# Score products and row maxima moved three to four slots later, and the load of x moved one iteration ahead

## The diff under test

The quads of a group were computed one per slot, in slots 1 to 7 of the iteration two after the group entered and slot 0 of the next. Now quads 0 to 3 are computed two per slot in slots 4 and 5, and quads 4 to 7 two per slot in slots 0 and 1 of the next iteration: the first of a slot's pair behind the slot's `st_bank` and `pv_bank` products, the second at the slot's end. VectorE's row maxima stand at the start and near the end of the same slots. max_T stands behind the slot's `gate_up` instead of ahead of it, and in slot 5 GpSimd takes `split_max` after the product into h, not before. SyncE issues the load of x for the next iteration's group at the start of the iteration, ahead of the loads of qs and ks; before, it issued the load for the iteration's own group behind them. The loop runs one trip of four iterations fewer and the epilogue four iterations more.

```diff
-    LOOP = (DEPTH + UNROLL, GROUPS)
+    LOOP = (DEPTH + UNROLL, GROUPS - UNROLL)
...
-        def quad(s):
-            return (s - 2) % SLOTS, 2 if s >= 2 else 3
+        def quads(s):
+            return {4: ((0, 1), 2), 5: ((2, 3), 2), 0: ((4, 5), 3), 1: ((6, 7), 3)}.get(s, ((), 2))
...
             # SyncE, ahead of the loop and at the start of each step
+            sp.dma_start(x_in[:, 0], x_g[0]).then_inc(x_loaded[0], 16)
...
+                if live(-1):
+                    g, e = it + 1, (p + 1) % 2
+                    wait_from(sp, xn_ready, 2 * (g - 1))
+                    sp.sem_inc(passed["sp"], 1)
+                    sp.dma_start(x_in[:, e], x_g[g]).then_inc(x_loaded[e], 16)
                 if live(2):
...
                 if live(0):
                     g, e = it, p % 2
-                    wait_from(sp, xn_ready, 2 * (g - 1))
-                    sp.sem_inc(passed["sp"], 1)
-                    sp.dma_start(x_in[:, e], x_g[g]).then_inc(x_loaded[e], 16)
...
             # GpSimd
-                    if s == 5 and live(2):
-                        split_max(it - 2, 0)
                     if s >= 3 and live(5):
...
+                    if s == 5 and live(2):
+                        split_max(it - 2, 0)
...
             # VectorE: row_max(s, 0) at the start of every slot; row_max(s, 1) at the end of
             # slots 0, 1 and 4, and in slot 5 behind hidden_low(0)
+                def row_max(s, half):
+                    js, off = quads(s)
+                    if js and live(off):
+                        g, j = it - off, js[half]
+                        b = j // 4
                         dve.wait_ge(s_ps, 8 * g + j + 1)
                         wait_from(dve, m_split, 4 * (2 * g + b - 1))
                         dve.tensor_reduce(mneg[:, b, 4 * (j % 4):4 * (j % 4) + 4], s_bank[:].rearrange("p (h t) -> p h t", h=4),
                                           AX.X, ALU.max, negate=True).then_inc(max_ready, 1)
...
             # TensorE
-            def max_T(g, b, quads_before):
+            def max_T(g, b):
                 pe.wait_ge(m_split, 4 * (2 * g + b) + 4)
-                pe.wait_ge(max_ready, quads_before)
+                pe.wait_ge(max_ready, 8 * g + 4 * b + 4)
...
-                def scores(s):
-                    j, off = (s - 1) % SLOTS, 2 if s >= 1 else 3
+                def scores(s, half):
+                    js, off = quads(s)
...
                         if j == 0:
                             pe.wait_ge(ops_loaded[e], OPS_LOADS * nth(trip, p, off) + OPS_LOADS)
+                            wait_from(pe, mT_ready, 2 * g)
+                        if j == 4:
+                            pe.wait_ge(mT_ready, 2 * g + 1)
                         wait_from(pe, max_ready, 8 * g + j)
...
+                    scores(s, 0)            # behind st_bank and pv_bank of the slot
...
                     if 2 <= s and live(5):
                         gate_up(s)
-                    if s >= 5:
-                        scores(s)
+                    if s == 2 and live(3):
+                        max_T(it - 3, 1)
+                    if s == 6 and live(2):
+                        max_T(it - 2, 0)
...
                     if 4 <= s < 7 and live(6):
                         hidden_T(s)
+                    scores(s, 1)
```

More of the change, by code:

```diff
@@ L728, in step @@
                                           AX.X, ALU.max, negate=True).then_inc(max_ready, 1)
+                for s in range(SLOTS):
+                    row_max(s, 0)
                     if s == 0:
@@ L737, in step @@
                         quantise_x1(10, 11)
+                        row_max(0, 1)
                     if s == 1:
@@ L754, in step @@
                             low_part(xqT, XQT, xqT_hi, xqT_lo, it - 4)
+                        row_max(1, 1)
                     if s == 2:
@@ L782, in step @@
                                               bv_t[:].rearrange("p b (h c) -> p (b h) c", c=16), ALU.add).then_inc(v_ready, 1)
+                        row_max(4, 1)
                     if s == 5:
@@ L786, in step @@
                             hidden_low(0)
+                            row_max(5, 1)
                         if live(4):
@@ L873, in step @@
                 it = trip * UNROLL + p
-                def scores(s):
-                    j, off = (s - 1) % SLOTS, 2 if s >= 1 else 3
-                    if live(off):
-                        g, e, b = it - off, (p - off) % 2, j // 4
+                def scores(s, half):
+                    js, off = quads(s)
+                    if js and live(off):
+                        g, e, j = it - off, (p - off) % 2, js[half]
+                        b = j // 4
                         if j == 0:
                             pe.wait_ge(ops_loaded[e], OPS_LOADS * nth(trip, p, off) + OPS_LOADS)
+                            wait_from(pe, mT_ready, 2 * g)
+                        if j == 4:
+                            pe.wait_ge(mT_ready, 2 * g + 1)
                         wait_from(pe, max_ready, 8 * g + j)
[L883 to L886, removed]
                         for i in range(4):
@@ L946, in step @@
                         down(it - 7, 1)
-                    if s == 0:
-                        scores(s)
                     if s == 1 and live(1):
@@ L952, in step @@
                         transposes(c_in[:, (p - 1) % 2], CT).then_inc(cT_ps, 1)
-                    if s == 1:
-                        scores(s)
                     if s == 1 and live(5):
@@ L960, in step @@
                         heads_T(it - 4, 1, OT1, it)
-                    if s == 2 and live(3):
-                        max_T(it - 3, 1, 8 * (it - 2) + 1 if live(2) else 8 * (it - 3) + 8)
                     if s == 2 and live(1):
@@ L982, in step @@
                         ins.then_inc(v_ps, 1)
-                    if 2 <= s <= 4:
-                        scores(s)
                     if s == 6 and live(3):
                         heads_T(it - 3, 0, OT0, it)
-                    if s == 6 and live(2):
-                        max_T(it - 2, 0, 8 * (it - 2) + 5)
                     if 2 <= s and live(5):
                         gate_up(s)
-                    if s >= 5:
-                        scores(s)
+                    if s == 2 and live(3):
+                        max_T(it - 3, 1)
+                    if s == 6 and live(2):
+                        max_T(it - 2, 0)
                     if s == 3 and live(4):
```

## The program it belongs to

```python
def block(x, ctx, g_xattn, g_ffn, ...):
    x = x + tanh(g_xattn) * attention(layernorm(x), ctx, ctx)   # softmax(Q K^T / 4) V, then W_o
    x = x + tanh(g_ffn) * ffn(layernorm(x))
    return x

def ffn(x):                        # fp4_linear quantises both operands, then multiplies
    return fp4_linear(silu(fp4_linear(x, w_gate)) * fp4_linear(x, w_up), w_down)
```

## Baseline

| | before |
|---|---|
| median of 3 runs | 2802.67 us (2795.97 to 2835.87) |
| the profiled execution | 2800.6 us |
| its span | 2798.8 us |
| mean granted TensorE clock | 0.877 |
| TensorE busy | 2252.0 us (80%) |
| VectorE busy | 2110.7 us (75%) |
| ScalarE busy | 1136.0 us (41%) |
| GpSimd busy | 1117.2 us (40%) |
| row maximum of a quad (L727), mean of one | 683 ns (x512) |
| chain that ended last, by share | PE 37%, DMA 19%, issue 13%, SPq 12%, DVE 8%, POOL 7% |

### One profiled run, no edit

How to read it: one execution, slowest core, us unless ns; L and a number is a source line. 1 busy time by engine, 2 the same in 40 slices (tenths; PEclk the granted TensorE clock), 3 DMA queues, 4 the chain that set the end, 5 groups by cost and what they waited for, 6 DMA issues and landing times.

```text
span 2798.8 us, 58927 instructions
## 1 busy us (share of the span) xinstructions
PE 2252.0 (80%) x18354; PEld 1820.4 (65%) x18354; DVE 2110.7 (75%) x4210; ACT 1136.0 (41%) x2707; POOL 1117.2 (40%) x1480
## 2 busy tenths in 40 slices
PE   2467988887888888888888878888888888888886
PEld 2346766676666667676666767666666667666765
DVE  7247777877878778777877778777777777777786
ACT  1233444443444344344444434434444434434431
POOL 0224443443444344444344344344434434434432
PEclk6678888988999889899999899889889889989998
DMA  2444334434434434443443443444343344344310
GB/s 67 87 92 91 84 76 94 92 70 89 91 72 88 90 69 89 92 85 79 94 92 69 89 89 79 81 92 88 75 94 82 78 90 83 78 89 92 70 34 14
DMA packets 206546, 227.00 MB, mean 81 GB/s; under 512 B 27072, under 2 KB 193728, under 8 KB 193984
## 3 DMA queue, kind: packets, MB, share of 16 engines
q1 hardware_dynamic: 206272, 223.36, 38.5%
HBM read 154.60 MB, written 67.11 MB: 79 GB/s over the span
## 4 chain that ended last, share of the span: by engine, by line
PE 37%; DMA 19%; issue 13%; SPq 12%; DVE 8%; POOL 7%; ACT 2%; DVEq 0%; POOLq 0%; ACTq 0%
PE ring L830 24%; DMA ks<-k_scr 13%; SPq L394 5%; SPq L360 4%; DMA k_scr<-kparts 4%; PE s_bank L889 3%; PE pv_bank L937 3%; SPq L357 2%; POOL kf L424 2%; DMA x_in<-in_x_dram 2%; PE ring L862 2%; PE st_bank L924 2%; POOL h L485 2%; POOL kparts L428 2%; PE ring L849 2%
## 5 line engine op out<-in xcount | busy, mean ns | idle before, releaser
L830 PE MATMUL ring<-wguT,xqT 128*128 128x512 f32 (+1 forms) x2304 | 632.2, 413 | 2.2 <-DVE xqT L639 2.2
L830 PEld LDWEIGHTS ring<-wguT,xqT 128*128 128x128 f32 x2304 | 429.1, 203 | 85.4 <-issue 25.9
L727 DVE TENSOR_REDUCE mneg<-s_bank 128x4 f32<-128x512 f32 x512 | 349.5, 683 | 176.7 <-PE s_bank L889 99.2
L547 ACT ACTIVATE pr<-st_bank 128x512 f32<-128x512 f32 x512 | 306.5, 599 | 386.9 <-PE st_bank L924 386.9
L485 POOL TENSOR_TENSOR h<-u_t,yh 128x256 f32<-128x256 f32 (+1 forms) x384 | 308.4, 809 | 366.5 <-DVE u_t L712 366.3
L889 PE MATMUL s_bank<-ks,qs 96*128 96x128 bf16 x2048 | 228.0, 240 | 264.1 <-DMA ks<-k_scr 234.4
L889 PEld LDWEIGHTS s_bank<-ks,qs 96*128 96x128 bf16 x2048 | 131.4, 107 | 348.4 <-issue 223.1
L830 PE MATMUL ring<-wdT,hqT 128*128 128x256 f32 (+1 forms) x2304 | 344.9, 300 | 3.0 <-DVE hqT L639 3.0
L830 PEld LDWEIGHTS ring<-wdT,hqT 128*128 128x128 f32 (+1 forms) x2304 | 304.9, 199 | 22.7 <-DVE hqT L639 4.1
L576 ACT ACTIVATE tanh_t<-ring 128x256 f32<-128x256 f32 (+1 forms) x384 | 140.5, 366 | 312.4 <-PE ring L830 305.1
L924 PE MATMUL st_bank<-qs,ks 99*128 99x128 bf16 x2048 | 217.5, 233 | 61.2 <-issue 47.4
(11 more groups left out here) (117 smaller groups left out, 4472.5 us busy)
## 6 DMA issues: line engine op xcount, KB each, us to landing
ks<-k_scr SPq DMA_DIRECT2D x384, 128.0 KB, 7.1
q_scr<-qparts SPq DMA_DIRECT2D x384, 64.0 KB
k_scr<-kparts SPq DMA_DIRECT2D x384, 64.0 KB
qs<-q_scr SPq DMA_DIRECT2D x64, 384.0 KB, 4.6
x_in<-in_x_dram SPq DMA_DIRECT2D x64, 256.0 KB, 8.0
c_in<-in_ctx_dram SPq DMA_DIRECT2D x64, 256.0 KB, 8.1
qs<-q_scr SPq DMA_DIRECT2D x64, 256.0 KB, 5.4
xr<-in_x_dram SPq DMA_DIRECT2D x64, 256.0 KB, 2.8
```

What stands on the lines that cost most here:

```text
L547: nc.scalar.activation(pr[:, s % 2], st_bank[:, s % 2].rearrange("p (h t) -> p h t", h=4), ACT.Exp)\
L727: dve.tensor_reduce(mneg[:, b, 4 * (j % 4):4 * (j % 4) + 4], s_bank[:].rearrange("p (h t) -> p h t", h=4), AX.X, ALU.max, negate=True).the ...
L830: ins = pe.matmul(dst, lhs[a][k], rhs[b][k], start=(k == 0 and i == 0), stop=(k == n - 1 and i == 2))
```

## Measured

Change in run time: -0.65%.

| | before | after |
|---|---|---|
| median of 20 runs each | 2812.97 us | 2794.12 us |
| ratio | 1 | 0.9935 (95% interval 0.9915 to 0.9954) |
| span of the profiled execution | 2798.8 us | 2791.0 us |
| first and last output update (o_sb) start at | 270.9 and 2795.4 us | 249.6 and 2787.6 us |
| TensorE, VectorE busy | 2252.0, 2110.7 us | 2218.6, 2169.8 us |

A forecast was written before the change was run, and what follows sets the result against it. The prediction took TensorE to bound the loop, waiting most for the read-back of ks. From 2803 us it took off 250 and added 110, giving 2663; likeliest 2650 us, range 2530 to 2770.

The forecast's parts named there:

- 200 us for the waits for ks: TensorE ahead of a group's first score quad: nearly all of 234.4 us in 52 waits covered, 200 us off.
- 50 us for the clock: TensorE's granted clock drops after some waits for ks: roughly 4 us each, for some fifteen, another 50 us off.
- VectorE's waits for x: VectorE's 143.5 us wait for x goes, but mostly lay beside TensorE's own wait; nothing counted.
- 15.5 us: Time from the quad in slot 1 to the one in slot 4, taken as how much later the first quad comes.
- 80 us for two hand-overs of the single score bank: TensorE waits for row maxima between close quads at slots 4 and 0: 0.5 to 0.8 us each, 64 groups.
- 30 us for a late split: Late maxima of quads 6 and 7 in slot 1 delay GpSimd's split, max_T and the quantisation halves: 30 us added.
- The strongest objection in the prediction: VectorE late in slots 0 and 4, both handovers wait 2.30 us per group: 294 us, near 2877; slower by over 2%: 0.09.

## Looking back

### Why the prediction was wrong

**The aim: right. Its worth: too much.** The prediction took off 200 us for the waits for ks and 50 us for the clock, 250 in all, and counted nothing for VectorE's waits for x. The waits for ks went from 234.4 to 14.3 us. In the kernel before, with the read-back alone cut short, the time fell by 7.25%, about 203 us: TensorE's idle time fell by 117.3 us and its busy time by 80.1 us, at a granted clock of 0.919 instead of 0.877. So the waiting was sized too high, since other waits took up half of it, and the clock not too high. The same cut in the changed kernel still took off some 33 us, all of it busy time (2218.6 to 2183.0 us) and none of it waiting, so up to 33 of the 203 us may belong to the cut and not to the wait: the wait was worth some 170 to 203 us. (The first quad of a group moved by some 14 us, not 15.5: in slot 4 it now stands ahead of the work that it stood behind before. That was enough.) The load of x alone, moved in the kernel before, gave a ratio of 1.0022 (0.9990 to 1.0053): nothing, as was counted.

With the change itself TensorE's busy time fell by only 33.4 us (clock 0.877 to 0.908), and its idle time rose by 25.6 us.

**The failing step: what the new order costs.** The prediction added 80 us for two hand-overs of the single score bank and 30 us for a late split, 110 us in all. With the same short read-back in both, the old order took 0.9275 and the new one 0.9818 of the kernel before: the order alone costs about 153 us, give or take 19. With all transfers in place 186 us of the 203 were not realised (0.9935 less 0.9275 is 0.0660 of 2813): these 153, and the 33 that the cut still gives in the new order. Some 120 us lie between the sum and the result. Of these, 43 to 76 us are cost beyond the 110 and the rest is gain that was counted too high, depending on whether the 33 us belong to the cut or to the wait. The cost is where a whole mechanism was missing.

The 80 us were not far off for what they named: TensorE's waits of score quads for row maxima rose by 96.5 us. For the late split, TensorE's wait ahead of max_T rose by 42.3 us (3.6 to 45.9), where 30 were taken. What was left out is that VectorE, too, stands at each such hand-over, and that all work behind it in its program comes later. TensorE's waits for that work, the low part of hqT (3.0 to 111.0 us) and the gate (3.8 to 67.9 us), add 172 us, and no term of the sum held them. The strongest objection in the prediction, that both hand-overs might wait 2.30 us in every group, looked again only at the hand-overs.

**The main cause of the outcome:** the wait for ks (234.4 us, now 14.3) was exchanged for waits between TensorE, VectorE and GpSimd of about the same total: TensorE was idle for 546.8 us before and 572.4 us after. Of each half of a group the first quad moved by three slots and the last by one. So the eight row maxima were drawn together in four slots and stand in VectorE's program ahead of work that was ready. The last maximum of each half also moved from the start of slot 5 or 1 to near its end, while GpSimd's split of the maxima stayed in that slot, so that what stands behind the split in GpSimd's program comes later. The Trainium skill, in "PSUM — Partial Sum Buffer", section "Engine vs sequencer instructions", says that the queues of ScalarE, VectorE and GpSimd are strictly first in, first out. The traces agree: in the changed kernel VectorE idled 2.73 us at a row maximum and then ran the gate and the update of x1 without any wait. That the order is the cause is shown from both sides. With the read-back cut short in both, the new order costs the 153 us above. With the row maxima put behind other work in slots 1 and 5, and slot 4's second quad ahead of the transposes, the changed kernel took 2731.1 us (ratio 0.9702); with GpSimd's rstd also ahead of its split, 2687.3 us (0.9538). That is 0.0397, about 112 us (give or take 14), won back by order alone, of the 153.

**What fell on the way.** The late maximum of the last quad looks like the cause in the list of waits, with 128.6 us of VectorE waiting behind it. Moving that maximum 3 us earlier changed nothing that could be told (2798.2 us, ratio 0.9886, 0.9830 to 0.9942), and moving GpSimd's half of the quantisation ahead of the split made the kernel slower by some 3% (2870.5 us): a wait in a list is not a price.

**What stays open.** Some 41 of the 153 us, with an uncertainty of over 20, were not found by an order. In the kernel with rstd ahead of the split TensorE waits 144.4 us for the maxima's rows mT, so that split, max_T and this transfer are the next suspects; that was not tried. The shares within the order are not shown. No run kept one quad per slot and only started three slots later, and none tried the two better orders in the kernel before. VectorE's busy time also rose by 59.1 us with the change and fell again with the two orders (2169.8 to 2127.7 and 2102.1 us), so the 112 us hold what that is worth. And standing at row maxima is not the price in itself: in the fastest of the reordered kernels VectorE stands there for 235.1 us again (294.2 in the changed kernel), while TensorE's waits for hqT and u_t fell from 178.9 to 30.5 us.

### What to carry to other kernels

When work that two engines hand back and forth through one buffer is moved to cover a transfer, add up not only the waits at the buffer but the wait of everything that stands behind it in the program of each engine. Put work that is already due ahead of the instruction that must wait for the other engine, not behind it: here that gave back some 112 of 153 us. Spreading such steps one to a slot is the other way that suggests itself; it was not tried at the later place. And before believing a wait in the list, take it away alone: here a wait of 234 us was worth at most 203 us, and one of 129 us nothing in one way of removing it and a loss of some 3% in another.

### What the runs showed of the hardware

VectorE's instructions became longer without any change to them: the busy time rose by 59.1 us for the same 4210 instructions. The same instruction in two iterations of the changed kernel, with GpSimd's beside it (timeline; start us, us):

```profile
1417.69 1.17 POOL L427 TENSOR_TENSOR qf<-qf,qparts 128x512 f32<-128x512 f32 x1
...
1417.77 1.48 DVE L630 TENSOR_SCALAR qh_c<-qh_v 128x1408 uint16<-128x1408 uint16 x1
...
1460.86 0.53 DVE L630 TENSOR_SCALAR qh_c<-qh_v 128x1408 uint16<-128x1408 uint16 x1
1460.95 1.46 POOL L427 TENSOR_TENSOR qf<-qf,qparts 128x512 f32<-128x512 f32 x1
```

In the first, VectorE's instruction took 1.48 us instead of 0.53, with GpSimd's starting 0.08 us ahead; in the second, VectorE's starts 0.09 us ahead, and GpSimd's took 1.46 us instead of 1.17. In both, the one that starts second pays. Before the change the mean of this instruction was 517 ns, after it 949 ns. The Trainium skill, in "SBUF — State Buffer", section "Who interferes with whom", says that VectorE and GpSimd share a pair of ports and that "Issue order, not op shape, decides who blocks"; these two iterations agree. Why the new order brings the two together was not tried; after the change VectorE's instruction follows close behind its wait for GpSimd's half. With the half ahead of the split, VectorE was busy for 2117.8 us, and yet that kernel was the slowest, so the longer instructions are not what made the new order slow by themselves; what they are worth in the other kernels was not separated.
